# Sums of x and context by accumulating DMAs in a fused cross-attention and dense kernel

## The edit

The additions of x and context on GpSimd become four DMAs that GpSimd issues, each of which reads 512 KB of the context from memory and adds it into two batches of `xs`. Two semaphores, used in turn, count their landing; the waits on the old one are dropped or rewritten. On GpSimd the first of these issues stands between the low parts of the value weights, the second behind the first dense scaling, and all low parts of the dense weights stand ahead of the root of the first quad. On ScalarE the high parts of the dense weights and the turned rows 0 and 1 move ahead of copies of projections; on VectorE `x1_statistics(1)` and the turned rows move up in the same manner.

```diff
--- before.py
+++ after.py
@@ -215,7 +215,8 @@
         ctx_split = [sem("ctx_high"), sem("ctx_low")]
         step, pool_step, k_step = sems("dve_step pool_step k_step")
         wzt_mm, wzt_out, ffn_scaled, ffn_high, ffn_low = sems("wzt_mm wzt_out ffn_scaled ffn_high ffn_low")
-        ln0_mv, ln0_rstd, ln0_done, sum_done = sems("ln0_mv ln0_rstd ln0_done sum_done")
+        ln0_mv, ln0_rstd, ln0_done = sems("ln0_mv ln0_rstd ln0_done")
+        sum_done = [sem(f"sum_done{i}") for i in range(2)]
         p_mm, p_out, g_mm, weighed, z_mm, z_out, z_seen = sems("p_mm p_out g_mm weighed z_mm z_out z_seen")
         gn_ready, gn_mm, gn_root, dev_ready, dev_mm, gvar_ready = sems(
             "gn_ready gn_mm gn_root dev_ready dev_mm gvar_ready")
@@ -422,7 +423,8 @@
                 sp.wait_ge(x2_stored, 16 * B)
                 sp.wait_ge(lat_done, B)
                 sp.wait_ge(z_mm, B)
-                sp.wait_ge(sum_done, B)
+                sp.wait_ge(sum_done[0], 32)
+                sp.wait_ge(sum_done[1], 32)
                 for u in range(O_UNITS // 2):
                     output_weights(2 * u, 2 * u + 2)
                     spill(KV_END[0] + 7 + u, KV_END[0] + 8 + u)
@@ -488,11 +490,13 @@
                     s.settle()
                     nc.gpsimd.tensor_tensor(gn_s[:, at], gn_t[:, at], att_w[:, at], ALU.mult).then_inc(gn_root, 1)
 
-                def sums(first, last):
-                    for b in range(first, last):
-                        pool.wait_ge(ln0_done, b + 1)
-                        pool.wait_ge(c_in[b // 2], 16)
-                        nc.gpsimd.tensor_tensor(xs[:, b, :], xs[:, b, :], cs[:, b, :], ALU.add).then_inc(sum_done, 1)
+                def sums(i):
+
+                    pool.wait_ge(ln0_done, 2 * i + 2)
+                    if i >= 2:
+                        pool.wait_ge(sum_done[i % 2], 16 * (i // 2))
+                    pool.dma_start(xs[:, columns(pair(i)), :], ctx[columns(pair(i))].rearrange("b p d -> p b d"),
+                                   accum_op=ALU.add).then_inc(sum_done[i % 2], 16)
 
                 def biases(first, last):
                     for b in range(first, last):
@@ -509,10 +513,10 @@
                         nc.gpsimd.tensor_tensor(chunk(lo, u, unit), chunk(raw, u, unit), chunk(high, u, unit).bitcast(F32),
                                                 ALU.subtract).then_inc(split[LO], 1)
 
-                def dense_scaled():
+                def dense_scaled(first, last):
 
                     pool.wait_ge(ffn_in, 32)
-                    for k in range(KC):
+                    for k in range(first, last):
                         nc.gpsimd.tensor_tensor(ffn_sb[:, k], ffn_sb[:, k], scales_sb[:, k], ALU.mult)\
                             .then_inc(ffn_scaled, 1)
 
@@ -565,14 +569,16 @@
 
                 low(kv_split, kv_raw, kv_hi, kv_lo, 1, 3, KV_UNIT)
                 ln_root(0, ln0_mv, ln0_rstd)
-                low(kv_split, kv_raw, kv_hi, kv_lo, K_UNITS, KV_UNITS, KV_UNIT)
+                low(kv_split, kv_raw, kv_hi, kv_lo, K_UNITS, K_UNITS + 2, KV_UNIT)
+                sums(0)
+                low(kv_split, kv_raw, kv_hi, kv_lo, K_UNITS + 2, KV_UNITS, KV_UNIT)
                 ln_root(1, ln0_mv, ln0_rstd)
-                sums(0, 4)
-                dense_scaled()
+                dense_scaled(0, 1)
+                sums(1)
+                dense_scaled(1, 4)
+                dense_low(0, 4)
                 group_root(0)
-                dense_low(0, 3)
                 ln_root(0, ln1_mv, ln1_rstd)
-                dense_low(3, 4)
                 ln_root(1, ln1_mv, ln1_rstd)
                 biases(0, 2)
                 ln_root(2, ln0_mv, ln0_rstd)
@@ -583,7 +589,8 @@
                 low(q_split, q_raw, q_hi, q_lo, 1, 2)
                 ln_root(1, lat_mv, lat_rstd)
                 low(q_split, q_raw, q_hi, q_lo, 2, 3)
-                sums(4, B)
+                sums(2)
+                sums(3)
                 low(q_split, q_raw, q_hi, q_lo, 3, Q_UNITS)
                 group_root(1)
                 ln_root(2, ln1_mv, ln1_rstd)
@@ -632,7 +639,6 @@
 
                     act.wait_ge(c_in[i], 16)
                     if i >= 2:
-                        act.wait_ge(sum_done, QUAD)
                         act.wait_ge(ctx_split[LO], split("rows", 1))
                     quad_at = slice(2 * (i % 2), 2 * (i % 2) + 2)
                     nc.scalar.copy(cs_hi[i // 2][:, quad_at], cs[:, columns(pair(i))]).then_inc(ctx_split[HI], 1)
@@ -643,9 +649,9 @@
                     nc.scalar.copy(wzt_hi[:], bank(GN_BANK, P)).then_inc(wzt_out, 1)
                     nc.scalar.copy(wg_hi[:], wg_t).then_inc(wzt_out, 1)
 
-                def dense_high():
-
-                    for k in range(KC):
+                def dense_high(first, last):
+
+                    for k in range(first, last):
                         act.wait_ge(ffn_scaled, k + 1)
                         nc.scalar.copy(ffn_hi[:, k], ffn_sb[:, k]).then_inc(ffn_high, 1)
 
@@ -790,13 +796,16 @@
                 p_copy(2, 4)
                 context_high(KC + 1, KC + 2)
                 nc.scalar.copy(ident16[:], ident)
-                projected(4, 6)
-                dense_high()
+                dense_high(0, 3)
+                projected(4, 5)
+                dense_high(3, 4)
+                projected(5, 6)
                 projected(6, CTX_END[0])
                 projected(CTX_END[0], CTX_END[0] + 1)
                 normalise(0, ln1_rstd, ln1_done)
-                projected(CTX_END[0] + 1, CTX_END[0] + 3)
+                projected(CTX_END[0] + 1, CTX_END[0] + 2)
                 turned_high("x", 0, 2)
+                projected(CTX_END[0] + 2, CTX_END[0] + 3)
                 normalise(1, ln1_rstd, ln1_done)
                 projected(CTX_END[0] + 3, CTX_END[0] + 4)
                 normalise(2, ln0_rstd, ln0_done)
@@ -1008,7 +1017,7 @@
 
                 def first_sum(i):
 
-                    v.wait_ge(sum_done, 2 * i + 2)
+                    v.wait_ge(sum_done[i % 2], 16 * (i // 2 + 1))
                     v.wait_ge(gn_root, i // 2 + 1)
                     for b in pair(i):
                         v.wait_ge(z_out, b + 1)
@@ -1276,11 +1285,10 @@
                 group_shift(0)
                 projected(CTX_END[0], CTX_END[0] + 1)
                 first_sum(1)
+                x1_statistics(1)
                 projected(CTX_END[0] + 1, CTX_END[0] + 2)
-                x1_statistics(1)
-                turned_low("x", 0, 1)
+                turned_low("x", 0, 2)
                 projected(CTX_END[0] + 2, CTX_END[0] + 3)
-                turned_low("x", 1, 2)
                 x_statistics(2)
                 projected(CTX_END[0] + 3, CTX_END[0] + 4)
                 turned_low("x", 2, 3)
```

## The program it belongs to

```python
x = x + _L0_xattn_ref(_layernorm(x), ctx, ctx, Wt, Wp, Wg, Wz, gn_w, gn_b)
#   t, p, g = Wt@ctx, Wp@layernorm(x), Wg@ctx;  att = sum over groups of p*g
#   y = Wz_blocks @ (att * t);  yn = group-normalised y
#   return yn * gn_w + gn_b + ctx                      <- so x + ctx is needed
x = x + _L0_ffn_ref(_layernorm(x), weight_q, fp8_scales, bias)
#   w = weight_q * fp8_scales (blocks of 128);  return x @ w.T + bias
x = x + _L1_xattn_ref(_layernorm(x), ctx, Wq, Wk, Wv, Wo)
x = x + _L1_ffn_ref(_layernorm(x), kernel, bias)       # with fake quantisation
```

## Where the time went without the edit

| | before |
|---|---|
| median of 3 runs | 407.23 us (407.16 to 407.28) |
| the profiled execution | 407.92 us, span 406.1 us |
| TensorE matmuls busy | 389.7 us, 96% of the span |
| VectorE busy | 273.3 us, 67% |
| ScalarE busy | 209.8 us, 52% |
| GpSimd busy | 178.3 us, 44% |
| moved by DMA | 78.40 MB, mean 193 GB/s |

### Profiler output for the unedited kernel

The page is one execution under the profiler, slowest core; times in us unless marked ns, Lnnn a source line. Parts: engine busy times, 40 slices in busy tenths (PEclk is TensorE's granted clock), DMA queues, the critical chain, the costliest instruction groups (busy, mean ns, idle before and its releaser), DMA issues.

```text
span 406.1 us, 6386 instructions
## 1 busy us (share of the span) xinstructions
PE 389.7 (96%) x2148; PEld 325.8 (80%) x2148; DVE 273.3 (67%) x529; ACT 209.8 (52%) x516; POOL 178.3 (44%) x159
## 2 busy tenths in 40 slices
PE   7999899999999999999999999999999999999991
PEld 6778697789788878888888788878788888878890
DVE  3798969668454376423467477688587677868887
ACT  4773358744224324364487665565566465564330
POOL 0688667973300000084344334155546465365420
PEclk9999999999999999999999999999999999999997
DMA  7999824144455999799866764672927649321112
GB/s 260 393 388 408 324 79 174 61 128 159 128 155 159 287 401 328 234 336 329 270 229 159 190 163 110 170 175 96 238 77 198 172 137 248 105 49 39 27 60 77
DMA packets 45951, 78.40 MB, mean 193 GB/s; under 512 B 4704, under 2 KB 29280, under 8 KB 45024
## 3 DMA queue, kind: packets, MB, share of 16 engines
q1 hardware_dynamic: 45632, 77.48, 61.4%
q10 hardware_dynamic: 288, 0.52, 0.4%
HBM read 45.48 MB, written 29.36 MB: 184 GB/s over the span
## 4 chain that ended last, share of the span: by engine, by line
PE 74%; DVE 14%; DMA 5%; ACT 3%; SPq 2%; issue 2%; POOL 1%; DVEq 0%; ACTq 0%
PE psum L104 14%; PE psum L106 14%; PE psum L105 14%; PE psum L1578 6%; PE psum L1606 5%; PE psum L1608 4%; PE psum L1607 4%; DMA o_t<-o_t 3%; DVE xs L1015 2%; DMA cs<-in_ctx 2%; PE psum L1491 2%; PE psum L1493 2%; PE psum L1492 2%; PE psum L1440 2%; DVE stats L885 2%
## 5 line engine op out<-in xcount | busy, mean ns | idle before, releaser
L528 POOL TENSOR_TENSOR probs<-probs,small_all 128x1024 f32<-128x1024 f32 x32 | 60.6, 1895 | 82.0 <-DVE small_all L1127 82.0
L733 ACT ACTIVATE probs<-psum,small_all 128x256 f32<-128x256 f32 x128 | 59.3, 485 | 3.8 <-DVE small_all L1120 3.8
L742 ACT CAST p_t<-psum 128x512 fp32r<-128x512 f32 x64 | 34.5, 592 | 36.4 <-PE psum L1578 36.4
L1139 DVE TENSOR_TENSOR o_t<-psum,o_t 96x512 fp32r<-96x512 f32 x32 | 22.0, 686 | 43.9 <-ACT o_t L749 43.9
L1052 DVE SCALAR_TENSOR_TENSOR stage<-psum,stage 128x512 fp32r<-128x512 f32 x24 | 16.6, 692 | 41.3 <-ACT stage L702 41.3
L1132 DVE TENSOR_TENSOR p_t<-psum,p_t 128x512 fp32r<-128x512 f32 x64 | 40.8, 679 | 0.0
L1120 DVE TENSOR_REDUCE small_all<-psum 128x4 f32<-128x1024 f32 x32 | 38.8, 1212 | 2.2 <-PE psum L106 1.5
L104 PE MATMUL psum<-hid_hi,q_hi 128*128 128x512 f32 x96 | 38.2, 398 | 0.0
L106 PE MATMUL psum<-hid_hi,q_lo 128*128 128x512 f32 x96 | 37.5, 391 | 0.0
L104 PE MATMUL psum<-k_t,q_t 96*128 96x256 f32 x128 | 37.5, 293 | 0.0
L105 PE MATMUL psum<-hid_lo,q_hi 128*128 128x512 f32 x96 | 37.5, 390 | 0.0
(11 more groups left out here) (197 smaller groups left out, 1021.0 us busy)
## 6 DMA issues: line engine op xcount, KB each, us to landing
q_t<-q_scratch SPq DMA_DIRECT2D x32, 384.0 KB, 8.0
q_scratch<-stage SPq DMA_DIRECT2D x24, 384.0 KB, 6.2
v_scratch<-stage_v SPq DMA_DIRECT2D x16, 384.0 KB, 3.0
k_t<-k_scratch SPq DMA_DIRECT2D x8, 768.0 KB, 5.9
val<-v_scratch SPq DMA_DIRECT2D x8, 768.0 KB, 4.5
k_scratch<-stage SPq DMA_DIRECT2D x12, 384.0 KB, 3.3
q_raw<-in_w_q SPq DMA_DIRECT2D x6, 512.0 KB, 8.9
q_scratch<-stage SPq DMA_DIRECT2D x24, 128.0 KB, 6.7
```

What stands on the lines that cost most here:

```text
L528: nc.gpsimd.tensor_tensor(probs[j % 3][:], probs[j % 3][:], rinv[j % 2][:].unsqueeze(2).to_broadcast([P, G, 2 * P]), ALU.mult)\
L733: ins = nc.scalar.activation(probs[j % 3][:, h, :], scores(j)[:, h, :], ACT.Exp, bias=neg_max[j % 2][:, h:h + 1], accum_out=rsum[j % 2][:, ...
L742: nc.scalar.copy(p_t[j % 2][:, HI, c, :], bank(PT_BANK[c])).then_inc(pt_hi, 1)
```

## A guess before measuring

TensorE, busy 96% of the span, was taken as the bound; of its two waits, 1.76 us together, most likely about 1.2 us would be won, giving 406.1 us, range 404.9 to 408.5.

## Timing with the edit

The kernel now needs 1.9% more time.

| | before | after |
|---|---|---|
| median | 407.25 us (407.16 to 407.53, 4 runs) | 414.96 us (414.71 to 416.37, 4 runs) |
| ratio | 1 | 1.0191, 95% interval 1.0178 to 1.0205 |
| the profiled execution | 407.92 us, span 406.1 us | 415.0 us, span 413.2 us |
| VectorE busy | 273.3 us | 275.9 us |
| GpSimd busy | 178.3 us | 170.3 us |

The account below looks back on a forecast made before the run.

Parts of the forecast that it names:

- a DMA issue as about 1 us of GpSimd's time: On GpSimd, between scalings and dense subtractions: about 1 us guessed for the DMA issue, with no row to support it.
- the first sum: VectorE's costly link in the variance chain: 3.39 us beside GpSimd's subtractions, 1.41 us with GpSimd idle, so 1.98 us won.
- The strongest way to a slower kernel: On GpSimd: issues of 2 to 3 us delay last value-weight subtraction and root; about 409 us; chance of slower 0.23.
- Both waits of TensorE that were to be won: TensorE, first turn 0.89 us and first dense product 0.87 us: together 1.76 us, of which 0.2 to 1.7 us counted on.
- The DMAs that the first sums need: Accumulating DMAs issued from about 21 and 27 us, landing near 30 and 36 us, ahead of first sums at 38.32 us.
- timed the root by GpSimd's own queue: GpSimd scalings and subtractions, 13.3 us from near 24.5 us, precede the root; chain loses 0 to 2 us there.

## Looking back

### Why the prediction was wrong

The forecast was 406.1 us, 1.1 us faster; the kernel took 414.96 us, 7.7 us slower.

**The main cause.** One VectorE subtraction of two tiles in SBUF (the on-chip memory), which makes the low part of a piece of the context, took 10.19 us instead of 2.04 us, because it got no turn during seven GpSimd operations that followed a DMA issue of GpSimd. TensorE's group sums waited 7.94 us for what stood behind it on VectorE, and TensorE lost another 1.79 us, nearly all by running at the lower clock level after the wait (granted clock 0.50). With one wait added on GpSimd behind the first of the seven operations, and all else as in the change, the subtraction took 2.85 us and the kernel 407.38 us, the time of before. With one DMA issue of 32 KB put into the kernel before, ahead of its additions, a VectorE operation on four numbers took 9.42 us instead of 0.16 us, and the kernel 415.9 us. Adding in the DMA has no part in it: with plain DMAs, which leave the addition out, the kernel took 415.33 us. Nor has the transfer in flight: the 32 KB had landed at 31.3 us, and that operation waited until 34.26 us, when GpSimd's run was over. Nor has the order alone: with GpSimd's additions in the new order the longest of these subtractions took 2.31 us, and the kernel 410.79 us. What in the issue brings it about stays open.

**The step that failed.** The prediction priced a DMA issue as about 1 us of GpSimd's time. That price was nearly right (GpSimd's next operation started 1.02 and 0.81 us after the first two issues). But it put at nothing what an issue does to VectorE: it took for granted that behind the issue GpSimd and VectorE would go on taking turns as in the kernel before. It saw their conflict, since it counted the first sum (group norm plus x + context, on VectorE) at 3.39 us beside GpSimd's work and 1.41 us without it. It treated it as a fixed tax on operations side by side. The strongest way to a slower kernel that it named, an issue that holds GpSimd for 2 to 3 us and a time of about 409 us, was another mechanism and did not occur.

In the kernel before, the subtraction at 27.76 us ended at 29.80 us, 1.08 us after the addition of GpSimd that was under way had ended at 28.72 us: it waited for one operation and then ran. The Trainium skill, page "SBUF — State Buffer", section "Who interferes with whom", states that a VectorE instruction with two SBUF inputs contends with a GpSimd instruction that reads SBUF. The same page of the Trainium skill, section "SBUF: two separate sides", states that of two such instructions the one which starts first gets the shared ports for its whole instruction, and the other blocks. The trace of before agrees. The changed kernel differs: there VectorE waited for seven instructions, not for one, and the measurement decides.

**What held.** Freed from GpSimd's work beside it, the first sum took 1.42 us (1.41 us expected). Both waits of TensorE that were to be won, 0.89 us at the first turn and 0.87 us at the first dense product, went away, and in the changed kernel 2.50 us came back between the deviation sums and the first dense product. The DMAs that the first sums need landed 9.0 and 10.1 us after their issue (9.0 us expected), at 29.6 and 37.2 us, in time.

**A second step that failed, hidden by the first.** The prediction timed the root by GpSimd's own queue, and let a later root cost only the first sum. In the kernel with the added wait, where the dense subtractions stand ahead of the root as in the change, the small VectorE operations of the group's moments, from which the variance is made, ran beside them, and three of them took about 1.2 us each, against one before. One of these moments feeds a product of TensorE, the deviation sums, and the root needs the variance made from it. GpSimd ended its subtractions at 39.04 us, but the root started at 39.87 us, when the variance was there, and the first sum at 41.28 us, not between 38.3 and 40.3 us. TensorE waited 1.07 us at the deviation sums for a moment, and 0.59 us at the group sums for what stood behind the subtraction of 2.85 us. Together that is 1.66 us, which used up the 1.76 us won. So with the main cause taken away by that wait the change was still worth nothing (ratio 1.0002, 0.9992 to 1.0011). That this balance holds exactly in the changed kernel can't be read from it, as its wait of 7.94 us covers the smaller ones.

### What to carry to other kernels

Before a DMA is moved to GpSimd's queue, look at what GpSimd does next: where a run of elementwise operations follows without a real wait, a VectorE operation that reads two SBUF tiles may stand until the run ends; one wait for GpSimd's own first operation behind the issue ended that here. A wait in the program that is met already is no such pause: each of the four dense subtractions in the run of seven has one, for a high part that ScalarE had written by 32.80 us or earlier, ahead of the subtraction that needs it. The instruction that was recorded far longer than its twin here (10.19 against 1.22 us) was waiting, though the page calls it busy; where you see such a pair, look for the time at which it could start, and what ended just then on the other engine. When work on GpSimd is moved, see which small VectorE operations run beside it at the new place and whether TensorE waits for them.

### What the runs showed of the hardware

- A DMA issued by GpSimd changed how GpSimd's following operations and VectorE's operations on two SBUF tiles took turns, until GpSimd waited once or its run ended. A run of seven operations held VectorE for 10.19 us, one of eight for 9.42 us; without the issue a turn came after one operation. The record shows no sure sign of it: behind the accumulating issue the operations overlap by 0.5 us, behind the plain and the small issue by no more than in the kernel before. What in GpSimd's queue brings it about was not found.
- The second place where the change issues DMAs, at 82.45 us, had no such effect: GpSimd's next operation waited 0.45 us for ScalarE, and no operation of VectorE on two SBUF tiles fell into the two operations that followed.
- An issue is recorded with 1.25 to 1.71 us for 512 KB accumulated, 0.73 to 0.97 us for 512 KB plain and 0.77 us for 32 KB; GpSimd's next operation could start before the recorded end (0.81 us after the issue of 1.25 us).
- VectorE's operations on four numbers per partition waited for a GpSimd operation as large ones did: 0.16 us alone, about 1.2 us where each had to wait for one.
